# Attention pass of a four-layer graph network: each count block as one run of 16 matmuls, index lists fetched at landing

## The chip, the cores and the metric

The kernel runs as one program on one core of a Trainium2 chip. The metric is the device time of one execution in microseconds (us). A core has a matrix engine (TensorE, PE in the rows), a vector engine (VectorE, DVE), a scalar engine (ScalarE, ACT), GpSimd (POOL) and SyncE (SP). They run their own instruction streams and wait for one another on semaphores. ACT, POOL and SP also issue DMAs.

## The reference: what is computed

Four graph layers run in sequence on 6,250 nodes with 128 features and 106,250 edges (50,000 random pairs in both directions and a loop per node), sorted by destination. After each layer the node rows are added to the layer's result and normalised. The layers are an attention layer with 64 edge types, a two-convolution sum layer, a two-layer relational convolution with 8 edge types, and a two-basis relational layer. The change lies in the attention layer:

```python
att = jax.nn.leaky_relu(xt[src] @ a1 + r @ a2 + xt[dst] @ a3, negative_slope=0.2)
att = att - att.max()
att_exp = jnp.exp(att)
att_sum = jax.ops.segment_sum(att_exp, dst, num_segments=n)
msg = (att_exp / (att_sum[dst] + 1e-10))[:, None] * xt[src]
out = jax.ops.segment_sum(msg, dst, num_segments=n)
```

## The kernel before

Edges are cut into chunks of 128, four chunks to a quad. Since edges are sorted, a quad's destinations fall into a window of at most 40 nodes. A **half** is 16 chunks (four quads), a **turn** is two halves (k = 0 and 1), and there are 26 turns, so 52 halves, in each of the six passes p (GAT, the attention pass, is p = 0). All is double-buffered by k: msgs[k] holds the gathered source rows, idx[k] the row numbers, wo[k] the weights.

In one half of the attention pass, by engine:

- SP (turn, L570 to L574) waits until the half that last used buffer k is closed (chunk_done) and fetches the 16 index columns into idx[k].
- POOL (L697 to L710) waits for the list and for chunk_done, then issues 16 gathers (L708), one per chunk, that fill msgs[k].
- DVE (L1682 to L1748) makes one-hots and logits (L1694 to L1711, ending with a sum over 105 columns, L1711), adds the sums of the half before to acc (add_group, L1441 and L1446), waits until the gather has landed, forms att (L1727, L1729) and its maximum (L1731), exchanges it with PE (L1735, L1739), and makes the weights (L1747, L1748).
- ACT (turn, L777 to L796) takes the exponentials (L783, L784). Where the running maximum rose, it rescales the whole of acc (L792).
- PE transposes and spreads the maximum (L947, L949), multiplies messages by weights quad by quad (L963, 16 fp32 matmuls of 40 columns, each recorded as two instructions), and ends with the sums of weights (L975). This last one raises chunk_done and so closes the half.

Beside that the pass prepares **count blocks** for the later sum layer, which take the place of half of that layer's gathers. Two blocks, u = 2k and 2k+1 (here called the even and the odd block), are built per half. A block is four chunks of four bf16 matmuls of 490 columns (make_links, L932), 16 in all, into four PSUM banks. DVE makes their operands: four small one-hots at once (make_low, L1413) and four large position tables, one per chunk, in a ring of two (make_pos, L1421), so that the table of chunk i waits until PE has used that of chunk i-2. ACT empties the four banks (store_links, L771) and stores the block (L774). PE may begin the next block only when the banks are empty (cleared).

The order within a half is written out by hand. PE: chunks 0 and 1 of the even block, the exchange of the maximum, quad 0, chunks 2 and 3 of the even block, quads 1 and 2, chunks 0 and 1 of the odd block, quad 3, chunks 2 and 3 of the odd block, sums. DVE: the four tables of the half's odd block lie in the logits of the next half; the four of the even block lie behind add_group (two) and within the exchange of the maximum (two).

Node tiles of 512 nodes are finished on the way. One loop body holds two turns. In its second turn, node (linear map, normalisation, store) runs in the half k = 0 and node_end (clearing of acc, bf16 parts) in the half k = 1. I call these four halves in order plain, plain, **node half** and **end half**. The loop runs 11 times, over halves 6 to 49; six halves lie ahead of it and two behind.

## Time and profile before

| | us |
|---|---|
| median of three timed executions | 6075.48 |
| lowest, highest | 6064.16, 6079.30 |
| the profiled execution | 6063.83 |
| its span, first to last instruction | 6062.0 |
| attention pass: first to last gather issue | 58.7 to 1564.2 |
| PE busy in the span | 3689.4 (61%) |
| POOL busy | 4040.2 (67%) |
| DVE busy | 2233.0 (37%) |
| ACT busy | 525.1 (9%) |

The page's busy shares cover all six passes; what follows looks at the first 1600 us alone. A row of a timeline merges consecutive instructions of one kind (x8 is eight of them) and gives the time from the first start to the last end. What stands in brackets is how long the engine had been idle and who released it.

### The profile page before, as it was taken

The numbers are of one execution on the slowest core, as the hardware profiler recorded it, in microseconds if no ns is written. First come the engines' busy times: TensorE is split into PE (matmuls) and PEld (weight loads), VectorE is DVE, ScalarE is ACT, GpSimd is POOL, SyncE is SP. The second block draws the span as 40 slices with busy tenths as digits, with TensorE's granted clock in tenths as the row PEclk, the third lists the DMA queues.
The fourth block names the chain that finished last, engine by engine and source line by source line (L and its number), as shares of the span: only waits on it lengthen the run. The fifth ranks groups of instructions, "written<-read, shape, count | busy, mean of one in ns | idle before, by whom it ended". The sixth has DMA issues, their size and how long they took to land. (4 is left out here: it accounts for less than half of the span.)

```text
span 6062.0 us, 73765 instructions
## 1 busy us (share of the span) xinstructions
PE 3689.4 (61%) x21633; PEld 2809.1 (46%) x21634; DVE 2233.0 (37%) x6244; ACT 525.1 (9%) x909; POOL 4040.2 (67%) x4168
## 2 busy tenths in 40 slices
PE   5776776777799968897354555534444443444444
PEld 3343343343588867776333433333333333333333
DVE  5566666566534346665111111211111112221221
ACT  2222122222100000001000000000000000000000
POOL 4655655565477755554777777677777767777776
PEclk7666666676689989999555555655555555555555
DMA  4222222222366656665222222222222222222221
GB/s 103 74 76 76 75 78 71 70 81 77 100 165 167 170 147 169 171 173 156 53 81 76 71 80 80 91 52 56 56 57 56 56 51 52 57 56 56 56 57 51
DMA packets 441812, 530.82 MB, mean 88 GB/s; under 512 B 131664, under 2 KB 356435, under 8 KB 441675
## 3 DMA queue, kind: packets, MB, share of 16 engines
q0 software_dynamic: 133920, 276.53, 18.2%
q1 hardware_dynamic: 229323, 130.58, 8.3%
q10 hardware_dynamic: 78432, 122.26, 5.7%
q14 instruction: 97, 0.79, 0.0%
q8 instruction: 40, 0.66, 0.0%
HBM read 405.95 MB, written 124.17 MB: 87 GB/s over the span
## 5 line engine op out<-in xcount | busy, mean ns | idle before, releaser
L708 POOL DMA_INDIRECT msgs<-table_rel,idx x1664 | 1575.0, 947 | 572.8 <-issue 572.5
L963 PE MATMUL bank<-wo,msgs 128*128 128x40 f32 x4992 | 1076.9, 393 | 1150.2 <-DMA msgs<-table_rel,idx 803.6
L963 PEld LDWEIGHTS bank<-wo,msgs 128*128 128x128 f32 x4992 | 1041.9, 309 | 1260.3 <-DMA msgs<-table_rel,idx 709.5
L708 POOL DMA_INDIRECT msgs<-table,idx x832 | 880.7, 1059 | 678.7 <-DMA idx<-src_i 381.2
L708 POOL DMA_INDIRECT msgs<-table_gin,idx x832 | 791.2, 951 | 478.6 <-issue 291.6
L708 POOL DMA_INDIRECT msgs<-table_basis,idx x832 | 788.7, 948 | 271.5 <-issue 270.0
L932 PE MATMUL bank<-late,link_third 128*128 128x490 bf16 x1664 | 641.5, 558 | 253.6 <-DVE late L1421 175.6
L961 PE MATMUL bank<-wo,msgs 128*128 128x80 f32 x1664 | 403.7, 429 | 545.8 <-DMA msgs<-table_basis,idx 375.5
L1446 DVE TENSOR_TENSOR acc<-acc,bank 128x40 f32 x624 | 122.8, 197 | 1487.0 <-PE bank L963 1438.9
L961 PEld LDWEIGHTS bank<-wo,msgs 128*128 128x128 f32 x1664 | 367.8, 329 | 582.3 <-DMA msgs<-table_basis,idx 348.2
L1005 PE MATMUL bank<-msgs,xs 128*128 128x160 bf16 x5148 | 460.4, 257 | 65.4 <-DMA msgs<-links 33.8
L932 PEld LDWEIGHTS bank<-late,link_third 128*128 128x128 bf16 x1664 | 221.4, 143 | 558.8 <-issue 339.7
L1005 PEld LDWEIGHTS bank<-msgs,xs 128*128 128x128 bf16 x5148 | 431.7, 110 | 88.2 <-issue 48.1
L1421 DVE TENSOR_SCALAR late<-late 128x1960 bf16<-128x1960 f16 x416 | 307.6, 751 | 282.7 <-PE bank L932 282.2
L1444 DVE TENSOR_TENSOR acc<-acc,bank 128x80 f32 x208 | 49.6, 239 | 708.2 <-PE bank L961 685.9
L771 ACT ACTIVATE wo<-bank 128x490 bf16<-128x490 f32 x416 | 217.9, 576 | 724.1 <-PE bank L932 666.6
L987 PE MATMUL bank<-wo,msgs 128*128 128x40 f32 x1664 | 208.5, 284 | 22.6 <-DMA msgs<-table_gin,idx 22.3
L987 PEld LDWEIGHTS bank<-wo,msgs 128*128 128x128 f32 x1664 | 201.7, 195 | 36.4 <-DMA msgs<-table_gin,idx 24.9
L1005 PE MATMUL bank<-link_third,xs 128*128 128x160 bf16 x2496 | 190.9, 233 | 18.3 <-DMA link_third<-links 18.3
L1005 PEld LDWEIGHTS bank<-link_third,xs 128*128 128x128 bf16 x2496 | 176.8, 98 | 26.7 <-issue 26.7
L839 ACT ACTIVATE work<-bank,b_sb 128x512 f32<-128x512 f32 (+2 forms) x26 | 17.2, 662 | 1668.7 <-PE bank L1156 1017.5
L1751 DVE TENSOR_TENSOR bank<-bank,rel 128x320 f32<-128x320 f32 x312 | 140.3, 495 | 42.6 <-DVE acc L1444 8.3
(231 smaller groups left out, 3297.4 us busy)
## 6 DMA issues: line engine op xcount, KB each, us to landing
links<-wo ACTq DMA_DIRECT2D x208, 245.0 KB, 2.2
msgs<-links SPq DMA_DIRECT2D x156, 320.0 KB
link_third<-links SPq DMA_DIRECT2D x104, 320.0 KB
msgs<-table_rel,idx POOLq DMA_INDIRECT x1664
table_rel<-stage ACTq DMA_DIRECT2D x50, 512.0 KB, 3.0
table_rel<-late ACTq DMA_DIRECT2D x48, 512.0 KB, 3.2
msgs<-links SPq DMA_DIRECT2D x52, 360.0 KB
msgs<-table,idx POOLq DMA_INDIRECT x832
```

What stands on the lines that cost most here:

```text
L708: pool.indirect_dma_start(out=msgs[k][:, c, 0:width], out_offset=None, in_=tables[p], in_offset=bass.IndirectOffsetOnAxis(ap=idx[k][:, c:c ...
L771: nc.scalar.activation(link_out[h][:, FOURTHS[i] - first:FOURTHS[i + 1] - first], bank[BUILD[i]][:, 0:n], ACT.Copy).then_inc(cleared, 1)
L839: nc.scalar.activation(part(2, n), bank[2][:, 0:n], ACT.Identity, bias=bcol("bias1" if p == RGCN2 else "h_bias")).then_inc(a, 1)
L932: m = pe.matmul(bank[BUILD[n]][:, 0:FOURTHS[n + 1] - FOURTHS[n]], low_hot[u % 2][:, c, :], pos_ring[i % 2][:, FOURTHS[n]:FOURTHS[n + 1]], ...
L961: m = pe.matmul(o.rearrange("p (a w) -> p a w", a=2), msgs[k][:, c, 0:D], wo[k][:, :, c, :], **st)
L963: m = pe.matmul(o[:, 0:W], msgs[k][:, c, 0:D], wo[k][:, 0, c, :], **st)
L987: m = pe.matmul(bank[k][:, q * W:(q + 1) * W], msgs[k][:, c, 0:D], wo[k][:, 0, c, :], start=c % QUAD == 0, stop=c % QUAD == QUAD - 1)
L1005: m = pe.matmul(out_, xs[:, n, k, :], link_in[i % 3][:, :, (n - TP[i]) * W:(n - TP[i] + 1) * W], start=n + k == 0, stop=n == TILES - 1 and ...
L1421: vec.tensor_scalar(pos_ring[i % 2], count_row, pos[:, at:at + 1], None, ALU.is_equal).then_inc(pos_ready, 1)
L1444: m = vec.tensor_tensor(acc[:, :, win], acc[:, :, win], o.rearrange("p (a w) -> p a w", a=2), ALU.add)
L1446: m = vec.tensor_tensor(acc[:, 0, win], acc[:, 0, win], o[:, 0:W], ALU.add)
L1751: step(vec.tensor_tensor(one_hot[j], iota_8, over_8(rel[:, half_cols(T, k, j)]), ALU.is_equal))
```

## The change: what it does

Four engines' orders are changed, in the attention pass alone. The arithmetic is the same, and so is the number of instructions but for some waits.

- PE runs all four chunks of the even block in one run, behind the exchange of the maximum and ahead of the weights' wait and the messages. It runs all four chunks of the odd block at the head of the next half, ahead of everything there. After the last half flush does it.
- DVE makes tables 2 and 3 of the even block behind the weights instead of within the exchange.
- ACT stores the even block at the end of the half's own work, the odd one at the head of the next half.
- SP fetches the index list of a half as soon as the gather that last used the list has landed. It no longer waits for chunk_done.

The diff, cut to its core:

```diff
@@ SP @@
-                        sp.wait_ge(s["chunk_done", k], t)
+                        if p != GAT or not links:
+                            sp.wait_ge(s["chunk_done", k], t)
+                        elif first:
+                            sp.wait_ge(emptied, off)
+                            sp.sem_inc(waited, 1)
+                            sp.wait_ge(s["chunk_done", k], t)
+                        else:
+                            before = sp.snap(T * (16 * QUAD))
+                            for q in range(GQ):
+                                sp.wait_ge(landed[k][q], before)
+                            sp.sem_inc(waited, 1)
@@ ACT @@
-                def turn(T, t, _, middle=None, links=True):
+                def turn(T, t, first, middle=None, links=True):
                     for k in range(2):
+                        if links and not (first and k == 0):
+                            store_links(2 * (1 - k) + 1, T if k else T - 1)
                         if middle:
                             middle(2 * k)
...
-                        if links:
-                            store_links(k, T)
+                        if links and p == GAT:
+                            store_links(2 * k, T)
+
+                def flush(T, t, links=True):
+                    if links:
+                        store_links(SQ - 1, T)
@@ PE @@
+                def flush(T, t, links=True):
+                    if links:
+                        make_links(SQ - 1, range(QUAD), T)
...
                         building = p == GAT and links
                         if building:
-                            make_links(2 * k, (0, 1), T)
+                            if not (first and k == 0):
+                                make_links(2 * (1 - k) + 1, range(QUAD), T if k else T - 1)
+                            if middle and k == 0:
+                                middle(0)
+                                middle(1)
...
+                        if building:
+                            make_links(2 * k, range(QUAD), T)
                         pe.wait_ge(s["weights_ready", k], t + 1)
...
-                            if building and q == 0:
-                                make_links(2 * k, (2, 3), T)
-                            if building and q == 2:
-                                make_links(2 * k + 1, (0, 1), T)
-                        if building:
-                            make_links(2 * k + 1, (2, 3), T)
@@ DVE @@
-                            if links:
-                                make_pos(2 * k, (2,), T)
                             dve.wait_ge(gmax_t, t * 2 + (k + 1))
...
-                            if links:
-                                make_pos(2 * k, (3,), T)
                             dve.wait_ge(gmax_all, t * 2 + (k + 1))
...
                             vec.tensor_tensor(hot[:, 8:16, :], gat_hot[1], over_8(ex[:, k, 8:16]), ALU.mult).then_inc(s["weights_ready", k], 1)
+                            if links:
+                                make_pos(2 * k, (2, 3), T)
```

## Rows read from the trace of the kernel before

**Rows 1.** The page, part 2: granted TensorE clock in 40 slices of the span.

```profile
PEclk7666666676689989999555555655555555555555
```

**Rows 2.** Groups by line, 50 to 1600 us: busy us, mean ns | idle before <-releaser.

```profile
L708 POOL DMA_INDIRECT msgs<-table,idx x832 | 880.7, 1059 | 678.7 <-DMA idx<-src_i 381.2 <-issue 297.6
...
L932 PE MATMUL bank<-late,link_third 128*128 128x490 bf16 x1664 | 641.5, 558 | 253.6 <-DVE late L1421 175.6 <-ACT wo L771 49.3 <-DVE work L1796 18.7
...
L1421 DVE TENSOR_SCALAR late<-late 128x1960 bf16<-128x1960 f16 x416 | 307.6, 751 | 282.7 <-PE bank L932 282.2
...
L771 ACT ACTIVATE wo<-bank 128x490 bf16<-128x490 f32 x416 | 217.9, 576 | 724.1 <-PE bank L932 666.6 <-ACT wo L771 57.5
...
L1727 DVE TENSOR_TENSOR att<-s_q,msgs 128x16 f32<-128x16 f32 x52 | 9.3, 179 | 18.4 <-DMA msgs<-table,idx 7.5 <-DVE stage L1668 5.9 <-DVE xs L1831 4.9
...
L792 ACT ACTIVATE acc<-acc,alpha 128x12560 f32<-128x12560 f32 x5 | 53.8, 10763 | 2.1 <-ACT ex L784 2.1
```

**Rows 3.** Timeline, GpSimd: start, length, first gather of a half [idle before <-releaser].

```profile
255.55 0.94 POOL L708 DMA_INDIRECT msgs<-table,idx  x1 [11.71 <-DMA idx<-src_i]
...
746.95 0.94 POOL L708 DMA_INDIRECT msgs<-table,idx  x1 [4.24 <-DMA idx<-src_i]
...
775.24 1.36 POOL L708 DMA_INDIRECT msgs<-table,idx  x1 [7.40 <-DMA idx<-src_i]
...
808.31 1.20 POOL L708 DMA_INDIRECT msgs<-table,idx  x1 [11.55 <-DMA idx<-src_i]
...
836.37 0.99 POOL L708 DMA_INDIRECT msgs<-table,idx  x1 [5.14 <-DMA idx<-src_i]
...
863.00 0.94 POOL L708 DMA_INDIRECT msgs<-table,idx  x1 [4.23 <-DMA idx<-src_i]
...
1542.35 0.94 POOL L708 DMA_INDIRECT msgs<-table,idx  x1 [6.46 <-DMA idx<-src_i]
```

**Rows 4.** Busy time by stretch (columns: stretch, us, engines, PEclk, DMA, GB/s).

```profile
856.20:863.40 7.20, 3.61 (x23) 1.88 (x22) 5.13 (x19) 2.10 (x4) 2.67 (x3) 0.97 0.33 98
...
863.50:866.60 3.10, 2.84 (x8) 1.03 (x8) 2.10 (x6) 0.00 (x0) 2.39 (x3) 0.52 0.19 43
...
869.90:886.80 16.90, 16.44 (x56) 10.38 (x56) 9.53 (x15) 2.10 (x4) 10.93 (x11) 0.50 0.29 74
```

**Rows 5.** Timeline of a plain half (859.9 to 888.2 us).

```profile
859.93 28.80 SPq L574 DMA_DIRECT2D idx<-src_i  x2
...
864.77 0.17 DVE L1731 TENSOR_REDUCE gm<-att 128x1 f32<-128x16 f32 x1
...
882.99 1.88 DVE L1711 TENSOR_REDUCE s_q<-work 128x16 f32<-128x1680 f32 x1
```

**Rows 6.** Timeline of a node half and the end half behind it (772.2 to 833.2 us).

```profile
772.20 0.49 SPq L574 DMA_DIRECT2D idx<-src_i  x1
...
785.75 0.17 DVE L1731 TENSOR_REDUCE gm<-att 128x1 f32<-128x16 f32 x1
...
814.26 0.17 DVE L1731 TENSOR_REDUCE gm<-att 128x1 f32<-128x16 f32 x1
...
816.06 0.15 DVE L1739 TENSOR_TENSOR Rmax<-Rmax,bank 128x1 f32<-128x1 f32 x1
...
817.51 0.47 DVE L1748 TENSOR_TENSOR wo<-work,ex 128x320 f32<-128x320 f32 x1
```

**Rows 7.** Timeline, TensorE, at full and at half clock.

```profile
849.44 1.88 PE L963 MATMUL bank<-wo,msgs 128*128 128x40 f32 x16
...
856.79 1.84 PE L932 MATMUL bank<-late,link_third 128*128 128x490 bf16 x8
...
872.06 3.47 PE L932 MATMUL bank<-late,link_third 128*128 128x490 bf16 x8
...
875.32 3.47 PE L963 MATMUL bank<-wo,msgs 128*128 128x40 f32 x16
...
886.82 1.30 PE L975 MATMUL bank<-wo,ones 128*1 128x160 f32 x8
```

More of the change, by code:

```diff
@@ L760, in _, with store_links @@
                 KV, KA, KT = (n_steps(p, e) for e in range(3))
-                def store_links(k, T):
-                    for u in (2 * k, 2 * k + 1):
+                def store_links(u, T):
+                    if True:
                         act.wait_ge(pos_used, act.snap(T * (SQ * QUAD) + QUAD * (u + 1)))
@@ L775, in store_links, with turn @@
                                           link_out[h]).then_inc(links_out[h], 16)
-                def turn(T, t, _, middle=None, links=True):
+                def turn(T, t, first, middle=None, links=True):
                     for k in range(2):
+                        if links and not (first and k == 0):
+                            store_links(2 * (1 - k) + 1, T if k else T - 1)
                         if middle:
@@ L883, in _ @@
                     act.wait_ge(acc_zeroed, 1)
-                    edge_pass(act, p, needed, off, turn, (node, nothing, node_end))
+                    edge_pass(act, p, needed, off, turn, (node, nothing, node_end), flush=flush)
                 else:
@@ L934, in make_links, with turn @@
                         m.then_inc(pos_used, 1)
-                def turn(T, t, _, middle=None, links=True):
-                    if middle:
-                        middle(0)
-                        middle(1)
+                def flush(T, t, links=True):
+                    if links:
+                        make_links(SQ - 1, range(QUAD), T)
+                def turn(T, t, first, middle=None, links=True):
                     for k in range(2):
@@ L1201, in _ @@
                     edge_pass(pe, p, needed, off, turn, (node, node_read, nothing) if p == GAT else (node, node_end),
-                              setup=sweep_placed, main=pass_placed)
+                              setup=sweep_placed, main=pass_placed, flush=flush if p == GAT else None)
                 pe.wait_ge(v, KV * NT)
```

## The prediction

> **What bounds the kernel now.** I read the page's clock line first, then the groups of the attention pass, the gather starts of single halves, and last the timeline of four neighbouring halves. The clock line [rows 1] averages 0.6 to 0.7 of full speed in slices 1 to 10 (0 to 1600 us), where the change lies: PE works there at both of its levels, 1.2 and 2.4 GHz. In the groups [rows 2] the reader is to see that GpSimd is not late. It waits 381 us for index lists, but the consumer of the gathers, L1727 on DVE, waited for landings only 7.5 us in 52 halves. The waits that matter are mutual: DVE's position tables wait 282 us for PE (L1421), and PE's block matmuls 176 us for those tables and 49 us for ACT to empty the banks (L932). The pass is one chain that alternates between DVE and PE.
>
> The first gather of a half starts 3.1 us after a half closes (863.00 against 859.93, SP's issue at the close) [rows 3, 5], so gather starts measure the halves: 28.3, 33.1 (node), 28.1 (end) and 26.6 us, 116.05 us for the four from 746.95 to 863.00. Over the 11 runs of the loop it is (1542.35 - 255.55)/11 = 117.0 us, two rescales of acc (10.8 us each, L792) included.
>
> In the plain half of [rows 5] the maximum is ready at 864.94, 5.0 us after the close: add_group, four small one-hots, two tables, att. In the node half this takes 785.92 - 772.2 = 13.7 us, and in the end half 9.2 us (814.43, less the close 3.07 us before 808.31) [rows 3, 6]. So node adds 8.7 us to the chain and node_end 4.2. From there to the close all is PE with short answers from DVE and ACT: 23.3 us in the plain half [rows 5, 7], and in the 16.9 us up to the sums PE is busy for 16.4, at 0.50 of its clock [rows 4].
>
> **Prices.** Eight block matmuls take 3.47 us at half clock and 1.84 at full; 16 message instructions 3.47 and 1.88 [rows 7]. Per half that is, at half and at full clock: a block of 16 6.6 (16 starts 0.41 apart) or 3.7 us, the messages (32 instructions) 6.95 or 3.76 us. The sums are 1.3 us at either [rows 7].
>
> **The new chain, part by part.**
>
> (a) *Odd block at the head of the next half.* A half now closes without it, but the next half's DVE work hangs on it. DVE's table 2 waits for chunk 0, table 3 for chunk 1, and behind table 3 stand the logit sum and add_group. From the close: chunks 0 and 1 at half clock 3.3 us (1.85 at full), semaphore and table 3 0.15 + 0.75, logit sum 1.9 with its wait, then the old 5.0 us to the maximum: 11.1 us where it was 5.0. Chunks 2 and 3 of the odd block lie beside the logit sum and add_group, and ACT's emptying (four times 0.58 us and two gaps, about 2.9 us) ends before the even block needs the banks, except in the node half. There node's first matmul waits for both: the odd block's end (up to 6.6 us) plus 2.9 is 9.5 us, against 8 us for add_group; I add 0.75, half of the difference.
>
> (b) *Exchange of the maximum.* Before, PE came to it from chunks 0 and 1 of the even block, late in plain halves: the maximum was ready at 864.94 and PE busy with those chunks to the end of the stretch at 866.6 [rows 4, 5]. Where PE was idle the exchange took 816.06 - 814.43 = 1.6 us [rows 6]. PE is now idle in every half, 5 us or so, so 1.6 us throughout.
>
> (c) *Even block in one run.* It starts at half clock behind that idle. Table 3 waits for chunk 1 (3.3 us) and is ready 0.9 us later, before chunk 3 needs it at 4.9; the weights come at 2.0 us (817.98 - 816.02, [rows 6]). PE doesn't stall: 6.6 us if the clock never rises, 4.8 us (set by DVE's tables behind the weights) if it rises early. What the rows show of rising: it was at half through 863.5 to 866.6, filled by eight block matmuls without a break, and full right behind; it stayed at half through the 16.9 us from 869.9, in which block runs of eight alternate with messages [rows 4]. A run of 16 holds more unbroken block work than any piece before, so I let the clock rise in its course, at about 4.3 us (between 3.3 and the run's end): 10.5 matmuls at 0.41 and 5.5 at 0.23 give 5.5 us.
>
> (d) *Messages and sums without blocks between.* At full clock 3.76 us, at half 6.95. In the stretch from 856.2 to 863.4 the clock stayed at 0.97 over block work, eight message instructions, sums and 3.6 us of idle [rows 4]: it doesn't drop at once. I take 4.2 us, most at full clock, and 1.25 for the sums. The bank waits inside this stretch (49 us in all) go, since the even block is emptied beside the messages.
>
> Close to close, a plain half: 11.1 + 1.6 + 5.5 + 4.2 + 1.25 = 23.65 us. Node half 23.65 + 8.7 + 0.75 = 33.1. End half 27.85. Four halves: 108.25 instead of 116.05, so 7.8 us less, and 86 us in 11 runs of the loop.
>
> (e) *The eight other halves.* Six ahead of the loop: five intervals, three plain and two with a rescale; the former gain some 4 us each as plain ones do (27.5 less 23.65), the latter 2: 16 us. The last two halves gain 4 together. Against this the last odd block can't hide: its 16 matmuls, tables 2 and 3 and the emptying stand behind the last close, about 5 us.
>
> (f) *Index lists at landing.* GpSimd starts 3.1 - 0.8 = 2.3 us earlier after each close (what is left without the DMA lies between 0 and 3.1; 0.8 is my estimate). The wait it removes is 381 us in [rows 2], and I book nothing, since landings were not waited for. A group of gathers takes 21.5 to 22.9 us (775.24 to 808.31 - 11.55, 808.31 to 836.37 - 5.14) [rows 3]. With 2.3 us less GpSimd fits into 23.65 us: it would have been the bound near 26 otherwise, so the fetch is worth something only through the other edits. SP's next_rows is behind the same queue as before and waits for the same step of node. In the first half SP waits for emptied, which has its value at once.
>
> Sum: -86 - 16 - 4 + 5 = -101 us. The profiled execution (6063.8 us, span 6062.0) becomes 5963; the median lies 11.7 us above that execution, so I predict 6075.5 - 101 = 5975 us.
>
> A page of the Trainium skill bears on (c) and (d): TensorE: Matmul & The Clock Gate, section "Why this matters for your kernels", has it that continuous TensorE work brings full clock and keeps it, and that only idle gaps lose it. The 16.9 us stretch of [rows 4], 97% busy at 0.50, speaks against that as a general rule. By the rule the messages and the odd block would run at full clock throughout, which is the first rival.
>
> **Rivals.**
>
> *Clock held to the end, GpSimd the bound.* Even block 5.5, messages 3.76, sums 1.25, chunks 0 and 1 of the odd block 1.85, then 7.8 to the maximum and 1.6: 21.8 us. GpSimd needs 22.7 with its start, so plain halves take that: four halves 102 us, 14 less than now, -154 in the loop and -22 outside: 5900 us. For it: the 0.97 stretch. Against it: that stretch held block work too.
>
> *Clock drops midway in the messages.* 1.3 us more per half, 5.2 in four: the loop gains 29 us, the rest 6: 6040 us.
>
> *Slower: the clock is lost at the first message.* The messages then all run at half clock, 2.75 us more per half, four halves 119.25, 3.2 more than now: +35 in the loop, +40 with the tail. If the even run doesn't raise the clock either, 1.1 us more per half: +90. So 6115 to 6165 us. The place is the stretch from Rmax to the close, and it decides at about 1.95 us per half above my sum. For it: messages never ran with the clock rising in [rows 4]. Against it: the same rows show full clock over mixed work.
>
> *No effect.* The gains of (b) and (c) are eaten by (a): DVE's loop-end overhead, today under PE's work, or rescales, which now hold back the odd block. 6057 to 6094 us.
>
> **How the numbers follow.** Forecast 0.53 (its own range 5945 to 6010 us), GpSimd-bound 0.10, midway 0.16, slower 0.13, no effect 0.08. A measurement of this kernel tells changes above 0.3% (18 us) from none. Faster takes the first three, less 0.01: 0.78; same 0.10; slower 0.12. The range reaches from 5915, most of the way to the GpSimd-bound case, to 6065, past the midway case.
>
> **What would show it.** Gather starts of the four halves near 23.7, 23.7, 33 and 28 us apart; L708 no longer released by idx DMAs; rows of 16 block matmuls in 5 to 6 us that begin with 0.41 us spacing and end with 0.23; L932's wait for ACT gone; L1421 still waiting for PE, now at tables 2 and 3 of the odd block; an exchange of 1.6 us in each half. The later passes unchanged. I am wrong if the block runs take 6.6 us, if the messages take near 7, or if the time from close to maximum is clearly above 11 us in plain halves.

## The result, and the profile after

The changed kernel takes 5898.0 us (median of 4 runs, 5889.8 to 5901.2) against 6072.9 us before (4 runs, 6064.2 to 6079.3): a ratio of 0.971, 95% interval 0.9694 to 0.9728, or 175 us less. I had predicted 5975 us and a range from 5915 to 6065, so the sign was right and the size was not: the time lies 77 us under the forecast and outside the range. The profiled execution took 5900.1 us (span 5898.3) against 6063.8 (6062.0); the working below compares these two, 163.7 us apart.

Page of the changed kernel, the clock in 40 slices; it answers to [rows 1]:

```profile
PEclk8777777777889899996555555555555555555555
```

In slices 1 to 8 the granted clock is one tenth higher than before (slice 9 is the same); after the attention pass (from slice 10 on) only the position of the later passes has moved.

Groups by line of the changed kernel, 50 to 1500 us (busy us, mean ns | idle before <-releaser); they answer to [rows 2], with L718 for L708, L948 for L932, L1438 for L1421, L781 for L771 and L1744 for L1727:

```profile
L718 POOL DMA_INDIRECT msgs<-table,idx x832 | 879.9, 1058 | 502.6 <-issue 446.6 <-DVE ident_b L1322 54.4 <-DMA idx<-src_i 1.5
L948 PE MATMUL bank<-late,link_third 128*128 128x490 bf16 x1664 | 502.7, 465 | 31.3 <-ACT wo L781 18.4 <-DVE late L1438 7.7 <-issue 5.0
L1438 DVE TENSOR_SCALAR late<-late 128x1960 bf16<-128x1960 f16 x416 | 293.5, 728 | 158.4 <-PE bank L948 154.4
...
L968 PE MATMUL bank<-ident,gm 128*1 128x128 f32 x104 | 30.4, 395 | 391.6 <-DVE gm L1748 391.6
...
L1744 DVE TENSOR_TENSOR att<-s_q,msgs 128x16 f32<-128x16 f32 x52 | 9.5, 183 | 19.7 <-DMA msgs<-table,idx 8.9 <-DVE stage L1685 6.0 <-DVE xs L1846 4.9
```

The reader is to see five things. A block matmul takes 465 ns where it took 558. PE waits 31 us ahead of its blocks where it waited 254, and its wait for DVE's tables has gone from 176 to 8 us. DVE in turn waits 154 us for PE where it waited 282. And GpSimd's wait for index lists has gone from 381 to 1.5 us, while what consumes its gathers still waits for landings only 8.9 us in 52 halves (7.5 before). L968, the first matmul of the exchange, now collects PE's idle: 391.6 us, 7.5 a half, in which PE waits for the maximum.

Timeline of the changed kernel, a plain half (close 759.4 to close 781.8) with the end of the half before it, then a rescale and the odd block behind it; it answers to [rows 5 to 7]:

```profile
758.22 1.25 PE L992 MATMUL bank<-wo,ones 128*1 128x160 f32 x8
...
759.40 3.67 PE L948 MATMUL bank<-late,link_third 128*128 128x490 bf16 x16
...
769.35 0.17 DVE L1748 TENSOR_REDUCE gm<-att 128x1 f32<-128x16 f32 x1
...
769.57 0.58 PE L968 MATMUL bank<-ident,gm 128*1 128x128 f32 x2 [6.50 <-DVE gm L1748]
...
771.04 6.19 PE L948 MATMUL bank<-late,link_third 128*128 128x490 bf16 x16
...
777.07 3.66 PE L986 MATMUL bank<-wo,msgs 128*128 128x40 f32 x32
...
780.66 1.25 PE L992 MATMUL bank<-wo,ones 128*1 128x160 f32 x8
...
803.72 10.76 ACT L804 ACTIVATE acc<-acc,alpha 128x12560 f32<-128x12560 f32 x1 [0.49 <-ACT ex L796]
...
817.26 5.30 PE L948 MATMUL bank<-late,link_third 128*128 128x490 bf16 x16 [4.40 <-ACT wo L781]
```

The same half by stretches (stretch, us, then busy us and count of PE, PEld, DVE, ACT and POOL, granted clock, DMA share, GB/s):

```profile
752.80:759.40 6.60, 6.60 (x49) 4.92 (x48) 6.08 (x12) 2.10 (x4) 5.08 (x6) 1.00 0.39 116
759.40:763.10 3.70, 3.67 (x17) 1.32 (x16) 2.55 (x3) 0.00 (x0) 2.82 (x3) 1.00 0.26 57
...
771.00:777.00 6.00, 6.00 (x17) 2.34 (x18) 5.00 (x15) 0.40 (x2) 4.78 (x5) 0.54 0.20 44
777.00:782.00 5.00, 5.00 (x43) 4.29 (x42) 3.70 (x9) 2.10 (x4) 4.04 (x4) 1.00 0.51 152
```

The even run of 16 begins at half clock behind PE's idle and ends at full. Messages and sums run wholly at 1.00, where the stretch of [rows 4] with blocks between them stood at 0.50. And the odd block, right behind the close, runs at 1.00 as well: 16 matmuls in 3.67 us. In this half the clock falls only while PE is idle behind it.

It isn't so in every half. In 3 of the 52 (around 449 us, and around 1179 and 1261 us) the clock fell in the midst of the 32 messages, with PE busy all the time, and came back at the start of the odd block. Timeline and stretches of the first of them:

```profile
445.76 4.03 PE L986 MATMUL bank<-wo,msgs 128*128 128x40 f32 x32
449.72 2.29 PE L992 MATMUL bank<-wo,ones 128*1 128x160 f32 x8
```

```profile
445.60:448.80 3.20, 3.20 (x30) 3.18 (x29) 3.20 (x9) 2.10 (x4) 2.58 (x3) 1.00 0.39 110
448.90:452.30 3.40, 3.40 (x14) 1.71 (x14) 0.19 (x1) 0.00 (x0) 0.95 (x1) 0.50 0.38 118
```

For all four kinds of half, medians over the 11 runs of the loop, worked out from the starts in each trace (good to 0.2 us). The four numbers are first plain / second plain / node / end half; "close" is the end of the sums, "maximum" the end of the reduction at L1731 before (L1748 after):

| kernel | close to close | close to maximum | maximum to close | loop, us |
|---|---|---|---|---|
| before | 26.6 / 28.3 / 33.2 / 28.0 | 5.2 / 5.1 / 14.1 / 9.3 | 21.4 / 23.2 / 19.1 / 18.8 | 1287.0 |
| after | 23.6 / 21.6 / 30.7 / 26.8 | 11.0 / 10.0 / 18.9 / 14.2 | 12.4 / 11.6 / 11.6 / 12.4 | 1149.1 |
| odd block alone moved | 25.7 / 24.2 / 32.7 / 31.5 | 11.0 / 10.0 / 18.9 / 15.5 | 14.8 / 14.2 / 12.9 / 16.1 | 1251.2 |
| even block alone in one run | 20.5 / 20.5 / 29.8 / 28.3 | 5.2 / 5.2 / 14.0 / 9.5 | 15.2 / 15.3 / 15.9 / 18.9 | 1113.2 |
| odd run behind the messages | 20.5 / 20.5 / 30.0 / 27.8 | 5.3 / 5.3 / 14.1 / 9.7 | 15.2 / 15.3 / 15.9 / 18.2 | 1099.2 |
| messages issued twice | 29.5 / 28.4 / 38.1 / 33.2 | 11.7 / 10.9 / 20.5 / 15.7 | 17.6 each | 1424.5 |
| before, with filler matmuls | 27.3 / 27.2 / 30.5 / 31.0 | 5.2 / 5.0 / 14.0 / 9.3 | 22.1 / 22.2 / 16.6 / 21.8 | 1294.8 |

So the change lengthens the way from close to maximum by 4.8 to 5.8 us and shortens the way from maximum to close by 6.4 to 11.6. The kernel before didn't stand at half clock throughout, either: from weights to close its granted clock was 0.72, 0.53, 0.73 and 0.64 in the four kinds (medians). The half of [rows 5] is of the second kind.

### The profile page after: what moved, and what is told of

Its sections match the earlier page's. It is cut to its first block and busy times, and to the rows that moved or that the text cites. A ratio compares the mean times of both kernels' runs of the same rounds, so it can differ in the third digit from the quotient of the medians.

```text
span 5898.3 us, 73865 instructions
## 1 busy us (share of the span) xinstructions
PE 3470.9 (59%) x21633; PEld 2676.6 (45%) x21634; DVE 2217.0 (38%) x6244; ACT 525.3 (9%) x909; POOL 4047.4 (69%) x4168
## 3 DMA queue, kind: packets, MB, share of 16 engines
q0 software_dynamic: 133920, 276.53, 18.8%
## 5 line engine op out<-in xcount | busy, mean ns | idle before, releaser
L718 POOL DMA_INDIRECT msgs<-table_rel,idx x1664 | 1578.7, 949 | 575.5 <-issue 575.5
L986 PE MATMUL bank<-wo,msgs 128*128 128x40 f32 x4992 | 965.2, 368 | 1033.7 <-DMA msgs<-table_rel,idx 805.5
L986 PEld LDWEIGHTS bank<-wo,msgs 128*128 128x128 f32 x4992 | 921.4, 281 | 1116.4 <-DMA msgs<-table_rel,idx 712.5
L718 POOL DMA_INDIRECT msgs<-table,idx x832 | 879.9, 1058 | 502.6 <-issue 446.6
L718 POOL DMA_INDIRECT msgs<-table_gin,idx x832 | 793.5, 954 | 480.4 <-issue 290.5
L718 POOL DMA_INDIRECT msgs<-table_basis,idx x832 | 790.8, 950 | 271.9 <-issue 271.0
L984 PEld LDWEIGHTS bank<-wo,msgs 128*128 128x128 f32 x1664 | 367.8, 329 | 588.5 <-DMA msgs<-table_basis,idx 350.5
L948 PE MATMUL bank<-late,link_third 128*128 128x490 bf16 x1664 | 502.7, 465 | 31.3 <-ACT wo L781 18.4
L1438 DVE TENSOR_SCALAR late<-late 128x1960 bf16<-128x1960 f16 x416 | 293.5, 728 | 158.4 <-PE bank L948 154.4
L948 PEld LDWEIGHTS bank<-late,link_third 128*128 128x128 bf16 x1664 | 179.5, 118 | 321.0 <-issue 180.4
L781 ACT ACTIVATE wo<-bank 128x490 bf16<-128x490 f32 x416 | 218.0, 576 | 595.0 <-PE bank L948 538.0
L968 PE MATMUL bank<-ident,gm 128*1 128x128 f32 x104 | 30.4, 395 | 391.6 <-DVE gm L1748 391.6
L1004 PE MATMUL bank<-wo,msgs 128*128 128x40 f32 x1664 | 210.9, 286 | 23.9 <-DMA msgs<-table_gin,idx 23.9
L1004 PEld LDWEIGHTS bank<-wo,msgs 128*128 128x128 f32 x1664 | 204.1, 197 | 37.8 <-DMA msgs<-table_gin,idx 26.2
L968 PEld LDWEIGHTS bank<-ident,gm 128*1 128x1 f32 x104 | 4.4, 81 | 415.3 <-DVE gm L1748 415.3
```

The costliest lines, as they stand in the source:

```text
L718: pool.indirect_dma_start(out=msgs[k][:, c, 0:width], out_offset=None, in_=tables[p], in_offset=bass.IndirectOffsetOnAxis(ap=idx[k][:, c:c ...
L781: nc.scalar.activation(link_out[h][:, FOURTHS[i] - first:FOURTHS[i + 1] - first], bank[BUILD[i]][:, 0:n], ACT.Copy).then_inc(cleared, 1)
L948: m = pe.matmul(bank[BUILD[n]][:, 0:FOURTHS[n + 1] - FOURTHS[n]], low_hot[u % 2][:, c, :], pos_ring[i % 2][:, FOURTHS[n]:FOURTHS[n + 1]], ...
L968: pe.matmul(bank[7][0:1, 0:P], gm[:, k:k + 1], ident[:], start=True, stop=True).then_inc(gmax_t, 1)
L984: m = pe.matmul(o.rearrange("p (a w) -> p a w", a=2), msgs[k][:, c, 0:D], wo[k][:, :, c, :], **st)
L986: m = pe.matmul(o[:, 0:W], msgs[k][:, c, 0:D], wo[k][:, 0, c, :], **st)
```

## The experiments

Two questions: which part of the change brings the 175 us, and what sets the clock. Each time stands beside that of the kernel before on the same chip, with the ratio and its 95% interval.

### The fetch at landing, alone and left out

a_no_prefetch is the changed kernel with SP's old wait:

```diff
-                        (the wait for landed[k][q], and emptied in the first half)
+                        sp.wait_ge(s["chunk_done", k], t)
```

> The changed kernel with SP's old wait: the index list is fetched at the close of the half, not at landing. Theory 1 (the new orders of PE, ACT and DVE are all of the gain; the fetch is hidden, since SP fetches for buffer k while GpSimd still gathers into the other buffer, which it does to about 3 us past the close): 5900 us, within 10 of the changed kernel. Rival (GpSimd is the bound of the changed kernel's plain halves, as my first rival had it): each plain half becomes 22.3 + 2.3 or so, 25 of them and part of the others, about 5960 to 5970 us.

Measured 5888.0 us against 6069.5, ratio 0.9697 (0.968 to 0.9713), which overlaps the change's own 0.9694 to 0.9728. GpSimd waits 207 us for index lists again, and nothing behind it is late for that. That fits theory 1: in this change the fetch is worth nothing that can be measured.

b_prefetch is the kernel before with only SP's new wait (the same lines the other way round).

> The kernel before with SP's new wait alone. Theory 1: 6073 us, no change, since landings were waited for 7.5 us in 52 halves. Rival (the 381 us for which GpSimd waited for lists were in part on the path): 20 us or more faster, below 6053 us.

Measured 6090.3 against 6069.5, ratio 1.0034 (1.0022 to 1.0047): 21 us slower, where neither theory had expected anything. The plain halves are as before (26.6 and 28.3 us); the end half has 31.1 us instead of 28.0, nearly all of it between weights and close (18.1 us against 15.2, at a clock of 0.53 against 0.64), and the loop grew by 1307.8 - 1287.0 = 20.8 us, the whole difference. The fetch thus changed at which level the end half's matmuls ran. Through which of its timings, I didn't find out.

### The two blocks apart

f_even_only takes the odd block back to where it was; the even block stays one run of 16:

```diff
-                            if not (first and k == 0):
-                                make_links(2 * (1 - k) + 1, range(QUAD), T if k else T - 1)
...
+                            if building and q == 2:
+                                make_links(2 * k + 1, (0, 1), T)
+                        if building:
+                            make_links(2 * k + 1, (2, 3), T)
```

> The changed kernel with the odd block put back between and behind the quads of messages as before; the even block stays one run of 16 ahead of the messages, and the prefetch stays. Theory 1 (one unbroken stretch that begins with a run of 16 brings the clock to full and everything that follows without a pause runs there, wherever the odd block stands): even run 6.0, quads 0 to 2 2.8, odd block 3.7, quad 3 0.9, sums 1.25 to the close, then 5.0 and 1.6 as DVE no longer waits for the odd block's first chunks: about 21.3 us per plain half, held up by GpSimd at 22, so 5860 to 5900 us. Rival (the odd block at the head of the next half, where it gives PE a second unbroken run, is needed): near the middle, 5970 us or more.

g_odd_only does the other half of it: the even block is split around exchange and messages as before, the odd block stands at the head of the next half:

```diff
+                            make_links(2 * k, (0, 1), T)
...
-                        if building:
-                            make_links(2 * k, range(QUAD), T)
...
+                            if building and q == 0:
+                                make_links(2 * k, (2, 3), T)
```

> The changed kernel with the even block put back as before (two chunks ahead of the exchange of the maximum, two behind quad 0; tables 2 and 3 within the exchange); the odd block stays one run at the head of the next half, and the prefetch stays. Theory 1: messages begin after an idle of PE with no run of 16 ahead of them, so the clock is at half through messages (near 7 us) and the even block's second part (3.5), while the half still pays about 3 us for the odd block's first two chunks: 26 to 28 us per plain half, 6030 to 6090 us in all. Rival (half of the gain each, order alone counts): about 5985 us.

Measured, beside the same 6069.5: f_even_only 5862.3, ratio 0.9653 (0.9637 to 0.967), 207 us less; g_odd_only 6014.8, ratio 0.9914 (0.9894 to 0.9935), 55 us less. The even run alone brings more than the whole change. Moving the odd block is a gain on the kernel before and a loss on top of the even run: against f_even_only it adds 5.8, 4.8, 4.9 and 4.7 us from close to maximum and takes 2.8, 3.7, 4.3 and 6.5 off the rest, 2.9 us more for the four halves. The loops differ by 1149.1 - 1113.2 = 35.9 us, the times by about as much. f_even_only lies in the range of theory 1, but its plain halves take 20.5 us and weren't held up by GpSimd at 22; g_odd_only is outside both expectations, with plain halves of 25.5 and 24.2 us where I had said 26 to 28.

The numbers fit clock as the main gain of the even run. From maximum to close the plain halves fall from 21.4 and 23.2 us to 15.2 and 15.3, and messages and odd block wholly at full instead of half clock would be worth 3.2 + 2.9 = 6.1 us by the prices of the prediction. How much the waits that vanish with it (for emptied banks and DVE's tables) add was not measured apart.

Timeline of f_even_only, TensorE, a plain half and an end half:

```profile
743.93 2.77 PE L981 MATMUL bank<-wo,msgs 128*128 128x40 f32 x24
747.10 1.84 PE L946 MATMUL bank<-late,link_third 128*128 128x490 bf16 x8 [0.41 <-ACT wo L781]
748.78 0.98 PE L981 MATMUL bank<-wo,msgs 128*128 128x40 f32 x8
749.59 1.84 PE L946 MATMUL bank<-late,link_third 128*128 128x490 bf16 x8
...
831.70 3.45 PE L946 MATMUL bank<-late,link_third 128*128 128x490 bf16 x8 [1.09 <-DVE late L1437]
...
836.51 3.47 PE L946 MATMUL bank<-late,link_third 128*128 128x490 bf16 x8
```

In the plain half everything behind the even run is at full clock, blocks among messages too. In the end half the same instructions run at half clock behind a wait for DVE of 1.1 us (0.50 from 831.7 to 839.9 us; the 24 messages ahead of the wait had full clock). The same alternation of blocks of eight and messages was thus seen at either level: at full clock behind the even run, with a pause of 0.4 us inside it, and at half clock behind the pause of 1.1 us.

### Can PE be kept warm in its idle time?

d_before_warm is the kernel before with 8 matmuls ahead of the even block and 4 behind the exchange, whose results nobody reads:

```diff
+                            if not (_ and k == 0):
+                                warm(8)
...
+                            if links:
+                                warm(4)
```

> The kernel before, its orders untouched, with idle PE time filled by bf16 matmuls of 490 columns whose result nobody reads (spare bank 4): eight at the head of each half ahead of the even block, four behind the exchange of the maximum. Theory 2 (the gain of the change is TensorE's clock alone; the order of the blocks matters only through it): block runs and messages go at full clock, granted clock above 0.9 from the weights to the close, that stretch 11.5 to 12.5 us instead of 15.2 to 18.1, plain halves 21 to 23 us, 5850 to 5920 us in all. Rival (the order itself gains: the wait for emptied banks and the late exchange go): the added 12 matmuls only delay, 6050 us or more.

Measured 6079.3 against 6083.0, ratio 0.9993 (0.9981 to 1.0004): no change, a miss of theory 2 by some 160 us. Its timeline, TensorE, a node half and the end half behind it:

```profile
782.44 1.08 PE L971 MATMUL bank<-wo,msgs 128*128 128x40 f32 x8 [1.38 <-DVE wo L1756]
783.35 2.89 PE L936 MATMUL bank<-late,link_third 128*128 128x490 bf16 x8
786.03 2.52 PE L971 MATMUL bank<-wo,msgs 128*128 128x40 f32 x16
...
804.14 0.38 PE L953 MATMUL bank<-ident,gm 128*1 128x128 f32 x2 [3.18 <-DVE gm L1739]
...
805.50 1.81 PE L925 MATMUL bank<-late,ident_b 128*128 128x490 bf16 x4
807.82 1.90 PE L971 MATMUL bank<-wo,msgs 128*128 128x40 f32 x8 [0.51 <-DVE wo L1756]
809.52 3.47 PE L936 MATMUL bank<-late,link_third 128*128 128x490 bf16 x8
...
829.93 1.84 PE L936 MATMUL bank<-late,link_third 128*128 128x490 bf16 x8 [2.34 <-DVE late L1429]
```

And its stretches (columns as above):

```profile
799.70:801.00 1.30, 1.26 (x7) 0.39 (x4) 1.30 (x2) 0.00 (x0) 0.99 (x2) 1.00 0.21 51
807.80:824.20 16.40, 16.38 (x56) 10.38 (x56) 8.94 (x14) 2.10 (x4) 9.48 (x10) 0.50 0.27 74
```

Ahead of the exchange of the end half, and again at the head of the next half, the clock is full (1.00, eight matmuls in 1.84 us). But the fillers left PE idle for 3.2 us ahead of the exchange (804.14), and behind that idle the four fillers at 805.50 took 1.81 us where they take 1.00 at full clock. Then come 16.4 us in which PE is busy all the time, runs of eight and messages in turn, and the clock stands at 0.50. So this kernel doesn't settle whether idle time costs the clock: it left idle in, and lost the clock behind it. What it shows is that 16.4 us of this work without a gap didn't win the clock back. The Trainium skill, TensorE: Matmul & The Clock Gate, section "Why this matters for your kernels", advises to keep TensorE busy without gaps so that it comes to full clock and stays there; this stretch has no gap and doesn't agree with it.

Nor does the order of the matmuls alone keep this kernel at half clock. In the node half the same order had full clock for the better part (1.00 from 788.5 to 794.5 us). By kind of half the fillers did move the clock: from weights to close the node half takes 12.7 us (15.5 before), while the first plain half and the end half take 18.2 and 18.3 (15.6 and 15.2 before). Gain and loss cancel.

c_after_warm20 is the changed kernel with 20 such matmuls ahead of the exchange, i_even_warm14 is f_even_only with 14:

```diff
+                        if building and not (first and k == 0):
+                            warm(20)
```

> The changed kernel with 20 such matmuls whose result nobody reads ahead of the exchange of the maximum in each half, where PE idles 6.5 us. Theory 2: the clock is still or again full when the even block starts, so that block goes from about 6.1 to 4.85 us (then set by DVE's tables behind the weights), 1.2 us less in 52 halves: 5830 to 5850 us. Rival (the clock falls again within the exchange, or the added work delays the exchange): 5890 to 5930 us.

> The kernel with only the even block in one run (the odd one among the messages, 5862 us), with 14 such matmuls ahead of the exchange of the maximum in each half, where PE idles about 5 us. Theory 2: the even block starts at full clock, 1.2 us less per half: plain halves 19.3 instead of 20.5 us, 5800 us; GpSimd, whose gathers take 22 us per half, then has less room to catch up in the node and end halves and may give part back, so up to 5830 us. Rival (GpSimd already bounds that kernel): 5855 to 5870 us, no change.

Measured 5906.7 against 6083.0, ratio 0.9715 (0.9697 to 0.9732), for the first; ratio 0.965 (0.9632 to 0.9669) for the second, 5865.5 us. Neither gains on its base (0.9711 and 0.9653): misses of my theory by some 60 and 35 us. The rival of the second, no change, came out in its number; its reason, GpSimd as the bound, isn't shown. The timeline of the first, TensorE, a plain half and a node half, shows why:

```profile
755.00 4.29 PE L941 MATMUL bank<-late,ident_b 128*128 128x490 bf16 x20
761.65 0.38 PE L974 MATMUL bank<-ident,gm 128*1 128x128 f32 x2 [2.36 <-DVE gm L1754]
...
762.91 6.34 PE L952 MATMUL bank<-late,link_third 128*128 128x490 bf16 x16
...
788.53 6.31 PE L941 MATMUL bank<-late,ident_b 128*128 128x490 bf16 x20 [1.34 <-DVE work L1817]
...
795.84 1.84 PE L952 MATMUL bank<-late,link_third 128*128 128x490 bf16 x8
798.56 1.63 PE L952 MATMUL bank<-late,link_third 128*128 128x490 bf16 x7 [0.88 <-DVE late L1444]
```

In the plain half the fillers were done 2.4 us before the maximum came, the clock fell all the same, and the even run took its 6.3 us. In the node half it did run at full clock, but then waited 0.9 us for DVE's tables 2 and 3, which stand behind the weights, while the fillers had pushed the exchange back (the even run starts 3.0 us behind the maximum instead of 1.5). The even run's mean fell only from 5.40 to 5.04 us. In that half it took 4.6 us to its last end with DVE's wait in it, so DVE bounds what full clock can give, near the 4.8 us that the prediction named.

### How many messages does the full clock last for?

h_messages_twice is the changed kernel with every message matmul issued twice in a row of quads, so that 64 follow each other instead of 32:

```diff
-                        for q in range(GQ):
+                        for q in [q for q in range(GQ) for _ in range(2 if building else 1)]:
```

> The changed kernel with each quad's message matmuls issued twice in the attention pass (the second overwrites the first with the same values), so that 64 message instructions in a row stand between the even block and the sums instead of 32. Theory 2a (once raised, the clock holds over any unbroken message work): 3.7 us more per half, close to 7.4 us for the messages, +190 us: about 6090 us. Rival (my prediction's: message work can't hold the clock for long, the changed kernel's messages only just fit into what is left of it): the later ones run at half clock, and so does the odd block behind them; messages 9 to 12 us, +5.5 to +10 us per half, 6180 to 6400 us.

Measured 6217.1 against 6083.0, ratio 1.0232 (1.0209 to 1.0255). Timeline of TensorE and stretches of one half:

```profile
751.25 10.85 PE L986 MATMUL bank<-wo,msgs 128*128 128x40 f32 x64
```

```profile
751.30:754.60 3.30, 3.30 (x31) 3.30 (x30) 2.34 (x5) 2.10 (x4) 0.00 (x0) 0.97 0.32 101
...
755.00:758.50 3.50, 3.50 (x19) 3.50 (x18) 2.71 (x6) 0.00 (x0) 0.00 (x0) 0.50 0.19 72
758.50:762.00 3.50, 3.50 (x17) 3.45 (x17) 0.00 (x0) 0.00 (x0) 0.00 (x0) 0.50 0.00 0
```

Sixty-four at full clock would take 2 x 3.66 = 7.3 us; they took 10.85. The first 31 ran at 0.97, then the clock fell to 0.50 with PE busy without a break and stayed there for the rest, though DVE and GpSimd had nothing to do with it in the last stretch. So the fear behind two of my rivals was sound in kind, and so was the rival here: messages alone do lose the full clock. One set of 32 was mostly over before that happened, in 49 of the 52 halves of the changed kernel. The table shows the cost: 129 us for four halves where the change has 103.

### The fetch where halves are short, and a better place for the odd block

k_even_nofetch is f_even_only with SP's old wait (the edit of a_no_prefetch).

> The kernel with only the even block in one run (5862 us) and SP's old wait for the index lists. Its plain halves take 20.5 us, less than the 22 us of their gathers, so if the early fetch is worth anything it is here. Theory 1 (the fetch is hidden behind the gather into the other buffer, since GpSimd still works through that one): 5855 to 5875 us. Rival (GpSimd is the bound of this kernel, each half then waits 2 to 3 us more): 5920 us or more.

Measured 5895.8 against 6068.4, ratio 0.9715 (0.9695 to 0.9735), where f_even_only has 0.9653 (0.9637 to 0.967): about 35 us are lost, some 20 more than theory 1 allowed and 25 less than the rival asked for.

l_odd_after_messages is f_even_only with the odd block as one run of 16 between messages and sums, so that it hangs neither among the messages nor on the next half's chain:

```diff
-                            if building and q == 2:
-                                make_links(2 * k + 1, (0, 1), T)
                         if building:
-                            make_links(2 * k + 1, (2, 3), T)
+                            make_links(2 * k + 1, range(QUAD), T)
```

> The kernel with the even block in one run, and the odd block too, all 16 of it between the messages and the sums of the same half (prefetch kept). Theory 3 (what costs in f is the end half, where DVE's loop-end overhead makes the odd block's table late by 1.1 us, the pause costs the clock, and the mixed rest runs at half): the tables are needed 0.9 us later and a run of 16 can win the clock back, so the end half falls from 28.3 towards 26, plain halves stay at 20.5: 5835 to 5855 us. Rival (a block run right behind messages loses the clock as the doubled messages did): plain halves grow by 1 to 2 us, 5890 us or more.

m_odd_after_messages_nofetch is the same with SP's old wait.

> The kernel of l_odd_after_messages with SP's old wait for the index lists. Theory 1: the same time as l within 12 us. Rival (the fetch matters once the halves are shorter than the gathers): 40 us or more slower than l.

Measured, all beside the same 6068.4: l_odd_after_messages 5845.8 (5836.5 to 5848.7), ratio 0.9629 (0.9607 to 0.9651), the best of all; m_odd_after_messages_nofetch 5872.7, ratio 0.9682 (0.9661 to 0.9702). So l beats the change by some 50 us and the kernel before by 223; its interval overlaps that of f_even_only. Its time is where theory 3 put it, but the reason isn't borne out: the end half falls to 27.8 us only, not towards 26, and the pause for DVE's table is still there (1.19 us ahead of the odd block of the end half at 816.94 us). m lies 27 us behind l, between the two expectations.

Timeline of l_odd_after_messages, TensorE, the same kind of half:

```profile
744.89 5.50 PE L946 MATMUL bank<-late,link_third 128*128 128x490 bf16 x16
750.23 3.66 PE L981 MATMUL bank<-wo,msgs 128*128 128x40 f32 x32
753.72 3.67 PE L946 MATMUL bank<-late,link_third 128*128 128x490 bf16 x16
```

The odd block costs 3.6 us here, at full clock. At the head of the next half it takes as long, but there DVE's tables 2 and 3 wait for it, and behind them the logit sum, add_group and the maximum: 4.8 to 5.8 us.

What the late fetch costs in m_odd_after_messages_nofetch, from its groups by line:

```profile
L708 POOL DMA_INDIRECT msgs<-table,idx x832 | 896.6, 1078 | 470.4 <-issue 295.3 <-DMA idx<-src_i 175.1
...
L1731 DVE TENSOR_TENSOR att<-s_q,msgs 128x16 f32<-128x16 f32 x52 | 9.6, 186 | 41.0 <-DMA msgs<-table,idx 30.2 <-DVE stage L1672 5.9 <-DVE xs L1833 4.9
```

and the same line in l_odd_after_messages:

```profile
L1741 DVE TENSOR_TENSOR att<-s_q,msgs 128x16 f32<-128x16 f32 x52 | 9.4, 180 | 20.3 <-DMA msgs<-table,idx 9.5 <-DVE stage L1682 5.9 <-DVE xs L1843 4.9
```

Landings are waited for 30.2 us instead of 9.5, and 1122.5 - 1099.2 = 23.3 us go in the loop; the times differ by 26.8. It shows in one kind of half: the second plain half takes 22.8 us, not 20.5, and 7.2 from close to maximum, not 5.3. A group of sixteen gathers takes 20.5 to 23.0 us in all these kernels (medians by kind of half). Once a plain half is shorter than that, GpSimd's 2 to 3 us for the list count.

## Why the prediction was right or wrong, point by point

**The sum.** In the terms of the prediction, profiled execution against profiled execution:

| part | predicted | measured |
|---|---|---|
| loop, 11 runs | -86 | 1149.1 - 1287.0 = -137.9 |
| the five intervals ahead of it | -16 | 122.6 - 147.4 = -24.8 |
| the last two halves | -4 | 51.7 - 58.3 = -6.6 |
| first close (no odd block yet), and all behind the last close | +5 | (94.0 - 105.4) + (4480.9 - 4463.9) = +5.6 |
| sum | -101 | -163.7 |

Nearly all of the miss is in the repeated half, and the price for the last odd block came out right.

**(a), the odd block at the head: the step that failed.** I let its chunks 0 and 1 run at half clock, 3.3 us, and came to 11.1 us from close to maximum. They took 1.83 us, full clock, in all kinds of half; in the loop only three halves had them at half (3.2 to 3.4 us), each behind a rescale. Against my 11.1, 11.1, 20.55 and 15.3 us (58.05) stand 11.0, 10.0, 18.9 and 14.2 (54.1): 3.95 us too much for four halves. The clock alone makes 4 x 1.45 = 5.8 us too much, and the 0.75 us that I added for the node half's wait didn't come either. Two things took part of that back. What hangs behind the two chunks is 8.2 us, and I had 7.8. And the first plain half agrees with my 11.1 by luck only:

```profile
631.33 0.89 DVE L1711 TENSOR_TENSOR work<-bank,rel 128x320 f32<-128x320 f32 x2 [3.24 <-issue]
...
634.86 1.84 PE L948 MATMUL bank<-late,link_third 128*128 128x490 bf16 x8
...
636.70 1.36 DVE L1438 TENSOR_SCALAR late<-late 128x1960 bf16<-128x1960 f16 x2
...
637.48 1.84 PE L948 MATMUL bank<-late,link_third 128*128 128x490 bf16 x8 [0.78 <-DVE late L1438]
```

Chunks 0 and 1 ran at full clock here too, but DVE had stood for 3.2 us between two runs of the loop, waiting for nothing that the profile shows, and wrote table 2 late: PE waited 0.8 us for it, and the maximum came 1 us later. That overhead of the loop, 3.0 to 3.2 us in 10 of the 11 runs, stands in none of my terms; I had it under "No effect" alone. The error in the clock is an inconsistency of my own: (d) let most messages run at full clock, and (a) then took half clock for what follows them without a gap.

**(b), the exchange.** 1.5 us from 769.57 to 771.04, in each half; predicted 1.6.

**(c), the even run.** Predicted 5.5 us with the clock rising in its course. Measured 5.40 us in the mean of 52 from first to last start, 4.95 to 6.03 us to the first message in the two halves shown. Right, and the choice of 4.3 us for the rise was near: 4.6 in the mean of 52, between 2.6 and 5.9.

**(d), messages and sums.** Predicted 4.2 and 1.25; measured 3.59 (777.07 to 780.66) and 1.18 to 1.25, all at 1.00. The 0.55 us per half make 2.2 for the four: 48.0 us from maximum to close against my 50.2. (My price for the sums, 1.3 us at either clock, was misread from one row: where the clock had fallen they take 2.29 us, as at 449.72.) Close to close, by the medians, this makes 102.6 us for the four halves where I had 108.25, 62 us over the loop. The loop itself came out 52 us below my term, since it holds halves off the median: against 11 times its medians it is 10 us longer before and 20 now. Before, the two halves with a rescale were 7.3 us longer and those right behind them 3.0, while the third and fourth half behind were 4 and 2 us shorter (why, no run shows). Now three halves behind a rescale are 5.0 to 6.5 us longer, one of them behind the rescale ahead of the loop, and three that lost the clock among the messages 1.4 each. The rows at 803.72 and 817.26 show the way of the rescale: ACT rescales acc for 10.8 us while it should empty the even block's banks, and the odd block behind the close waits 4.4 us for it. I had named this under "no effect" and priced it in no term of the loop.

**(e)**, the other halves, inherited the error of (a) and (d) in proportion.

**(f), the index lists.** Booked at nothing, and worth nothing here, as a_no_prefetch shows. Wrong was my remark that GpSimd would otherwise have been the bound near 26 us: without the fetch the halves took 23.5 and 22.5 us. GpSimd may fall behind in a short half and catch up in a node or end half, which I left out when I set one group of gathers against one half. In those longer halves it was idle for 0.3 to 1.3 us only, so there was little left to catch up with.

**The rivals.** "Clock held to the end, GpSimd the bound" gave 5900 us, and the time is 5898. The clock part of it is what happened, and its 21.8 us for the chain is what the second plain half shows (21.6). Its GpSimd part isn't: plain halves went below the 22.7 us that it named as a floor, with 8.9 us of waits for landings in all. Its close hit is in part luck: its 102 us for the four halves lie beside the 102.6 measured, but come from a floor that didn't hold. I gave it a tenth and ended the range at 5915, although the stretch at 0.97 in [rows 4] spoke for it; the argument against it, that this stretch held block work too, was weak, since in the changed kernel the messages follow sixteen blocks. "Lost at the first message" was seen in no half. "Drops midway" happened in 3 of 52 halves, and with 64 messages it is what h_messages_twice shows.

**What stays open.** Why the clock falls among the 32 messages in three halves and not in the other 49; why alternating work wins the clock back in some halves of the kernel before and not for 16.4 us in others; and by what the fetch alone made the end half slower in b_prefetch. The runs show where it happens, not what tips it.

## What to carry to other kernels

Look at the order of the matmuls before their number: with short messages and blocks of eight in turn TensorE could stand at half clock for 16 us though it was busy all the time, and one run of 16 in front of the same messages brought nearly all of them to full clock. What alternates behind such a run can keep full clock, as the plain halves of f_even_only show; behind a pause of 1.1 us it stood at half. Place a block where no other engine waits for it: the same run of 16 was worth 50 us more behind the messages than at the head of the next half. When a prediction assumes a state for one step, carry the state on to the next one before choosing a price for it. A total that agrees can hide errors that cancel, so look at when the instructions ended. And judge an engine that is hidden by groups of halves, not by the shortest.

## What the hardware showed that I had not expected

- Full clock was lost under continuous work: 64 message matmuls in a row, PE busy 3.50 of 3.50 us, went from 0.97 to 0.50. In the changed kernel 32 messages, the sums and 16 block matmuls all ran at 1.00 in most halves, but in three of 52 the clock fell from 1.00 to 0.50 among the 32 messages, PE busy 3.40 of 3.40 us.
- Half clock outlasted continuous work: blocks of eight alternating with messages stood at 0.50 for 16.4 us without a gap. Behind the even run the same alternation ran at 1.00 (7.6 us in a plain half of f_even_only).
- Filler matmuls in part of the idle time bought nothing (ratio 0.9993 on the kernel before, 0.9715 with the change where it has 0.9711 without): the clock fell in the idle that was left, or other waits took the gain.
- A change of SP's wait alone, with no work added, moved the end half by 3.1 us through the granted clock and the kernel by 21 us.
